# A graph layer on one core: the slot rows of the edge sort get 28 slots in four column classes, and a tile one scatter

**Trace summary.** How to read it: one execution, slowest core, us unless ns; L and a number is a source line. 1 busy time by engine, 2 the same in 40 slices (tenths; PEclk the granted TensorE clock), 3 DMA queues, 4 the chain that set the end, 5 groups by cost and what they waited for, 6 DMA issues and landing times. The chain is left out here.

```text
span 3382.2 us, 84536 instructions
## 1 busy us (share of the span) xinstructions
PE 2608.3 (77%) x31883; PEld 2329.5 (69%) x31883; DVE 2679.4 (79%) x5331; ACT 1232.4 (36%) x2518; POOL 2177.0 (64%) x1893
## 2 busy tenths in 40 slices
PE   6951787788877877787888878787878788599990
PEld 6950666677766776677777767776667677499980
DVE  9973987787878778777888787787778888588884
ACT  7962433333433333333333333333333343201000
POOL 7317777777777777777777777777777774100002
PEclk8565888888988888888888888888888898899995
DMA  8023333333333333333333333333333333355631
GB/s 319 19 79 84 88 102 102 94 98 95 103 93 99 95 104 92 101 96 99 93 100 102 93 93 100 101 96 101 93 103 93 100 103 84 123 229 227 248 149 14
DMA packets 154076, 372.72 MB, mean 110 GB/s; under 512 B 84768, under 2 KB 84768, under 8 KB 150112
## 3 DMA queue, kind: packets, MB, share of 16 engines
q1 hardware_dynamic: 81188, 197.13, 17.2%
q0 software_dynamic: 69504, 164.37, 16.7%
q10 hardware_dynamic: 3004, 5.90, 0.5%
HBM read 261.83 MB, written 105.43 MB: 109 GB/s over the span
## 5 line engine op out<-in xcount | busy, mean ns | idle before, releaser
L657 POOL DMA_INDIRECT slot<-table,gidx x1616 | 1807.9, 1119 | 611.4 <-issue 608.4
L752 PEld LDWEIGHTS route<-parts,oh_r 128*128 128x128 bf16 x16160 | 1057.0, 97 | 64.1 <-issue 60.4
L752 PE MATMUL route<-parts,oh_r 128*128 128x148 bf16 x16160 | 1085.8, 227 | 2.0 <-DVE parts L1097 2.0
L987 DVE TENSOR_SCALAR oh_r<-iota_r,spot 128x1280 bf16<-128x1280 f16 x1616 | 787.4, 558 | 77.8 <-PE route L752 54.3
L803 ACT ACTIVATE routed<-route 128x444 bf16<-128x444 f32 (+1 forms) x808 | 374.5, 476 | 603.3 <-PE route L752 593.3
L766 PE MATMUL sums_f<-slot,oh_d 128*128 128x144 bf16 x1616 | 190.8, 300 | 488.7 <-DMA slot<-table,gidx 457.1
L766 PEld LDWEIGHTS sums_f<-slot,oh_d 128*128 128x128 bf16 x1616 | 167.9, 159 | 528.0 <-issue 459.1
L1426 PE MATMUL acc<-rows,onehot 128*128 128x147 bf16 x4080 | 330.7, 244 | 37.9 <-DVE onehot L1409 37.8
L1426 PEld LDWEIGHTS acc<-rows,onehot 128*128 128x128 bf16 x4080 | 330.5, 175 | 38.2 <-issue 38.2
L712 PEld LDWEIGHTS pwin<-win,oh_t 128*128 128x128 bf16 x4848 | 265.0, 117 | 131.9 <-issue 115.6
L1068 DVE TENSOR_TENSOR prod<-slot,got 128x256 f32<-128x256 f32 x202 | 84.4, 418 | 317.7 <-ACT parts L863 317.7
(11 more groups left out here) (222 smaller groups left out, 2857.3 us busy)
## 6 DMA issues: line engine op xcount, KB each, us to landing
rows<-perm SPq DMA_DIRECT2D x26, 2960.0 KB, 10.4
oh_t<-dst_row SPq DMA_DIRECT2D x101, 512.0 KB
attr<-in_edge_attr SPq DMA_DIRECT2D x101, 320.0 KB
slot<-table,gidx POOLq DMA_INDIRECT x1616
perm<-zeros SPq DMA_DIRECT2D x28, 740.0 KB
perm<-routed,sidx POOLq DMA_INDIRECT x202, 3.4
table<-tab SPq DMA_DIRECT2D x3, 676.0 KB, 5.5
weight_t<-weights SPq DMA_DIRECT2D x101, 8.0 KB
```

Source lines behind the costliest of these rows:

```text
L657: e.indirect_dma_start(out=slot[:, s, g, :], out_offset=None, in_=table0, in_offset=bass.IndirectOffsetOnAxis(ap=gidx[:, s, g:g + 1], axis ...
L752: mm = e.matmul(route[:, phase % 2, RC * (j - a):RC * (j - a + 1)], oh_r[:, GR * g + q, j, :], parts[:, s % 2, GR * g + q, :], start=(q == ...
L987: oh = e.tensor_scalar(oh_r[:, c], iota_r[:, :, :], spot[:, s % 2, c:c + 1], None, ALU.is_equal)
```

**Old kernel.**

| | before |
|---|---|
| time, median of 3 (lowest to highest) | 3371.99 us (3371.41 to 3380.54) |
| profiled execution: time, span | 3384.29 us, 3382.2 us |
| granted TensorE clock, mean | 0.851 |
| busy: TensorE, VectorE, ScalarE, GpSimd | 2608.3, 2679.4, 1232.4, 2177.0 us |
| moved by DMA | 372.72 MB, mean 110 GB/s |

**Task.**

```python
x = layernorm(x + segment_sum(x[src] * norm[:, None], dst))        # first layer
gate = silu(edge_attr @ W1.T + b1) @ W2.T + b2                     # 40 -> 48 -> 48
gate = gate + sum(emb[z[src]] * (emb[z[dst]] @ adaptW.T), -1)
msg = gate * x[dst] * (cw * node_vec[dst])[:, None]                # cw: cosine cutoff
agg = segment_sum(msg, src) / clip(segment_sum(node_vec[dst], src), 1e-8)
out = layernorm(x + layernorm(x + agg) * gamma + beta)
```

**Modification.** A tile is one unit instead of two groups. Its 16 columns form four classes of four; a row has 28 slots, seven for each class, so a column is matched against 7 slots and not 10 (112 routing matmuls for a tile, not 160). There are 51 buckets of 128 places with room for 248 rows each. A tile writes 128 rows of 8,288 bytes with one scatter, where it wrote two times 128 rows of 2,960 bytes. The scan that counted a group's columns is gone; matmuls over shifted columns take its place, in two banks. `sums` moves into a bank of `pwin`, so the picks wait for the sums to be taken. The final stage has one load and 56 matmuls over 124 lanes for each bucket.

```diff
-NB = (NP2 + 1) // 2
+NB = NP2
+HB = NB + NB % 2
-R = 10
+CC = 4
+CLASSES = G // CC
+S = 7
+R = CLASSES * S
+HS = R // 2
-CAP = 1024
-CLEAR = 768
+CAP = 248
+CLEAR = 200
+TP = CAP // 2
-PHASES = ((0, 3), (3, 6), (6, 8), (8, 10))
+PHASES = tuple((a, min(a + 3, HS)) for a in range(0, HS, 3))
...
                     def scatter(i, s):
                         t = U * i + s
                         e.wait_ge(sx, t + 1)
-                        wait_apart(e, rows_ok, NPH * NG * (t + 1), passed)
-                        for g in range(NG):
-                            e.indirect_dma_start(out=perm, out_offset=bass.IndirectOffsetOnAxis(
-                                ap=sidx[:, s, g:g + 1], axis=0), in_=routed[:, s % 2, g, :], in_offset=None
-                                ).then_inc(scattered[s % 2], 16)
+                        wait_apart(e, rows_ok, 2 * NPH * (t + 1), passed)
+                        e.indirect_dma_start(out=perm, out_offset=bass.IndirectOffsetOnAxis(
+                            ap=sidx[:, s:s + 1], axis=0), in_=routed[:, s % 2, :], in_offset=None
+                            ).then_inc(scattered[s % 2], 16)
...
+                                e.wait_ge(taken, min(U * i + s + 4, NT) if isinstance(i, int) else U * i + s + 4)
...
-                        e.matmul(flat, lowered[:, :], oh_b[:, :, :], start=True, stop=False, skip_group_check=True)
-                        e.matmul(flat, ones16[:, :], upto[:, :, :], start=False, stop=False, skip_group_check=True)
...
+                        for a, b in rank_banks:
+                            of, mine = ranks_of[:, a:b, :], oh_b[:, a:b, :]
+                            e.matmul(of, lowered[:, :], mine, start=True, stop=False, skip_group_check=True)
+                            for k in range(1, CC):
+                                e.matmul(of.rearrange(by_class, q=CC)[:, :, k:CC], ones16[:, :],
+                                         mine.rearrange(by_class, q=CC)[:, :, 0:CC - k], start=False, stop=False,
+                                         skip_group_check=True)
...
                                 for j in range(a, b):
-                                    for q in range(GR):
-                                        mm = e.matmul(route[:, phase % 2, RC * (j - a):RC * (j - a + 1)],
-                                                      oh_r[:, GR * g + q, j, :], parts[:, s % 2, GR * g + q, :],
-                                                      start=(q == 0), stop=(q == GR - 1))
+                                    k, slot_of = divmod(HS * m + j, S)
+                                    for c in range(CC * k, CC * (k + 1)):
+                                        mm = e.matmul(route[:, (NPH * m + phase) % 2, RC * (j - a):RC * (j - a + 1)],
+                                                      oh_r[:, c, slot_of, :], parts[:, s % 2, c, :],
+                                                      start=(c == CC * k), stop=(c == CC * k + CC - 1))
...
-                        wait_apart(e, marked, t + 1, passed)
-                        e.tensor_tensor_scan(upto[:, :, :].rearrange("p b q -> p (b q)"),
...
-                            e.dma_start(rows[:, s].rearrange("p a c -> p (a c)"),
-                                        perm[CAP * b:CAP * (b + 1), :].rearrange("(p a) c -> p (a c)", p=P)
-                                        ).then_inc(rows_in[s], 16)
+                            e.dma_start(rows[0:TP, b % RS].rearrange("p a c -> p (a c)"),
+                                        perm[CAP * b:CAP * (b + 1), :].rearrange("(p a) c -> p (a c)", p=TP)
+                                        ).then_inc(rows_in[b % RS], 16)
...
                             for c in range(COLS):
-                                mm = e.matmul(acc[:, h % 2, 0:3 * MW], onehot[:, h % 2, :, c],
-                                              rows[:, s, c, 0:3 * MW], start=(c == 0), stop=(c == COLS - 1))
+                                mm = e.matmul(acc[:, b % 2, 0:3 * MW], onehot[0:TP, b % 2, :, c],
+                                              rows[0:TP, b % RS, c, 0:3 * MW], start=(c == 0), stop=(c == COLS - 1))
                             mm.then_inc(used, 1)
```

More of the change, by code:

```diff
@@ L38 @@
 ROW = R * RC
-CAP = 1024
-CLEAR = 768
-CLEAR_LAST = 256
-AB = CAP // P
-ROW_SHARE = 6554.0
+CAP = 248
+CLEAR = 200
+CLEAR_EDGE = 152
+TP = CAP // 2
+ROW_SHARE = float(-(-65536 // S))
 SPARE = NB * CAP
-PERM = SPARE + NT * NG * P
+PERM = SPARE + NT * P
 EX = EM + 3 * C // 2
@@ L55 @@
 OR = 3
-DEEP = 2047
+DEEP = 2048
 def bc_mid(ap, n):
@@ L148, in build @@
         fixed = sb("fixed", [P, NP2, 3, EM + 1], BF16)
-        rstart_t = sb("rstart_t", [NB + 1, NG, NT])
-        delta_t = sb("delta_t", [NB + 1, NG, NT])
-        rstart16 = sb("rstart16", [P, NB, NG], BF16)
+        rstart_t = sb("rstart_t", [NB + 1, NT])
+        delta_t = sb("delta_t", [NB + 1, NT])
+        rstart16 = sb("rstart16", [P, NB], BF16)
         near = sb("near", [P, 1], I32)
@@ L202, in build @@
             near_1 = sb("near_1", [P, NP2], F32, ph)
[L203 to L208, removed]
+            rows_i = sb("rows_i", [P, NB], I32, ph)
+            rows_f = sb("rows_f", [P, NB], F32, ph)
+            rows16 = sb("rows16", [P, NB], BF16, ph)
+            goes_on = sb("goes_on", [P, NB], F32, ph)
+            run_r = sb("run_r", [P, NB], F32, ph)
+            edges_f = sb("edges_f", [P, NB], F32, ph)
             first_b = sb("first_b", [P, NB], F32, ph)
[L210 to L213, removed]
+            spare_g = sb("spare_g", [P, 1], F32, ph)
+            at_row = sb("at_row", [P, NB + 1], F32, ph)
+            rstart = sb("rstart", [P, NB + 1], F32, ph)
+            delta = sb("delta", [P, NB + 1], F32, ph)
             bad = sb("bad", [P, 1], F32, ph)
             bad16 = sb("bad16", [P, 1], BF16, ph)
+            over16 = sb("over16", [P, 1], BF16, ph)
             ok = sb("ok", [P, 4], F32, ph)
@@ L222, in build @@
             turned_f = ps("turned_f", [NB + 1, 2, 512], F32, ph)
-            tot = tot_bank[:, 0:NG * 2 * NB].rearrange("p (g b) -> p g b", b=2 * NB)
+            tot = tot_bank[:, 0:CLASSES * HB].rearrange("p (k b) -> p k b", b=HB)
             cum, all_rows = (sums[:, k, 0:NB] for k in range(2))
             parts = tab[:, :, 2 * EM:EM + EX].bitcast(BF16)
-            FILLS_LAST = -(-(CAP - CLEAR_LAST) // (CAP - CLEAR))
+            cleared = [CAP * b + CLEAR for b in range(NB)]
+            cleared += [CAP * b + CLEAR - (CAP - CLEAR) * (k + 1) for b in (0, NB - 1)
+                        for k in range(-(-(CLEAR - CLEAR_EDGE) // (CAP - CLEAR)))]
             (src_in, dst_in, wl, x_in, types_in, tready, tstored, types_got, qready, wz, io, blank, filled, keyed,
@@ L255, in _ @@
                     e.wait_ge(blank, 1)
[L256 to L262, removed]
+                    e.dma_start(table0[NODE_ROWS:NODE_ROWS + P, :], zeros[:, 0:2 * EX].bitcast(F32)).then_inc(filled, 16)
+                    for first in cleared:
+                        e.dma_start(perm[first:first + CAP - CLEAR, :].rearrange("a c -> (a c)").rearrange(
+                            "(p c) -> p c", p=P), zeros[:, :]).then_inc(filled, 16)
                     e.wait_ge(types_got, 16 * NP2)
@@ L334, in count @@
                                      start=False, stop=False, skip_group_check=True)
-                        by_group = by_col[:, s % OR].rearrange("p (g q) b -> p g q b", q=GR)
-                        for q in range(GR):
-                            mm = e.matmul(tot[0:NT], band[:, bass.ds(NT - 1 - t, NT)], by_group[:, :, q, :],
+                        by_class = by_col[:, s % OR].rearrange("p (k q) b -> p k q b", q=CC)
+                        for q in range(CC):
+                            mm = e.matmul(tot[0:NT], band[:, bass.ds(NT - 1 - t, NT)], by_class[:, :, q, :],
                                           start=False, stop=False, skip_group_check=True)
@@ L346, in _ @@
                     e.wait_ge(rows_ok, 1)
-                    for g in range(NG):
[L348 to L353, removed]
+                    e.matmul(cum[0:NT], before16[0:NT, 0:NT], rows16[0:NT, :], start=True, stop=True)
+                    e.matmul(all_rows, ones16[0:NT, :], rows16[0:NT, :], start=True, stop=True).then_inc(cum_ok, 1)
                     e.wait_ge(rows_set, 1)
                     for k, of in enumerate((rstart, delta)):
-                        for g in range(NG):
-                            mm = e.transpose(turned_f[:, k, NT * g:NT * (g + 1)], of[0:NT, g, :], ident[0:NT, 0:NT])
-                        mm.then_inc(rows_turned, 1)
+                        e.transpose(turned_f[:, k, 0:NT], of[0:NT, :], ident[0:NT, 0:NT]).then_inc(rows_turned, 1)
                     e.wait_ge(bad_ok, 1)
-                    e.matmul(faults[:, :], ones16[:, :], bad16[:, :], start=True, stop=True).then_inc(fault_ok, 1)
+                    e.matmul(faults[:, :], ones16[:, :], bad16[:, :], start=True, stop=False)
```

(161 more changed lines are left out.)

124 lines of the change are left out of this document (52 added, 72 removed).

**Forecast.** GpSimd's gathers and scatters were taken to bound the edge loop, and transfers to become the final stage's limit. Sum: 3372 - 154 + 15 - 20 - 55 - 7 = 3151; predicted 3150 us, 8 times in 10 between 3070 and 3250.

**Outcome.** Run time went up by 14.2%.

The time goes from 3377.12 us (3371.41 to 3380.54) to 3853.94 us (3848.38 to 3861.50), each the median of 8 runs: ratio 1.142, interval 1.140 to 1.143. The profiled execution took 3843.56 us with a span of 3841.5 us. The trace parts the 459 us between the two spans (3841.5 - 3382.2) cleanly. The first load of the final stage is issued at 2749.7 us, where it was at 2941.3, so everything up to it is 192 us shorter. From there to the end it takes 1091.8 us instead of 440.9, which is 651 us longer.

A forecast was written before the change was run, and what follows sets the result against it.

The forecast's parts named there:

- The step that failed: Final stage: loads at some 380 to 395 GB/s need 265 to 276 us, become the limit; stage gives back about 55 us.
- The strongest way to lose: Edge loop: scatter issue in proportion to bytes, 4.3 us a tile instead of 3.1; about 3434 us; slower overall: 0.07.
- one scatter less in each tile: Edge loop on GpSimd: a tile has one scatter, 101 x 1.53 us = 154 us less.
- a longer scatter: Edge loop: a row of 8,288 bytes instead of 2,960 may take longer to issue; 15 us allowed as a loss.
- shorter gathers: Edge loop: less VectorE work beside the gathers may shorten them a little; 20 us gain allowed, a guess.
- The saved routing matmuls and one-hots, the added ranking and the new wait: Edge loop: these savings and additions stay mostly hidden, as TensorE waits for the gathers, over 4 us in each tile.
- The forecast for it: Final stage: about 55 us back with transfers as the limit, plus about 7 us from first loads a third shorter.

**Why the prediction was wrong.**

**The main cause.** The change made the final stage's loads cover 124 lanes instead of 128, and such a load keeps only 4 of the 16 DMA engines busy. The trace after has a DMA share of 0.25 and 108 GB/s through nearly the whole stage, with four lines of a load in flight 97% of the time (2900 to 3500 us), so a bucket of 2.06 MB takes 19.0 us. The 51 of them take some 970 us of a stage of 1092 us, where the kernel before needed 441 for the stage. With buckets of 256 rows, and so loads over 128 lanes, and the rest of the change kept, the kernel took 3169.5 us instead of 3853.9. With the loads of the kernel before cut into 124 and 4 lanes and all else as it was, that kernel went from 3385.7 to 3821.8 us, at the same share of 0.25 and 109 GB/s.

**The step that failed.** The prediction said that the loads would run at some 380 to 395 GB/s, that the stage would be bound by them and give back about 55 us. The bound was right, the rate was not. It was read from loads over 128 lanes (379 GB/s at a share of 0.92, 244 at 0.62) and carried over to loads over 124 as if the lane count did not matter. At the real 108 GB/s the 104.8 MB of the stage take 970 us, not 265 to 276. The diff showed the new lane count, and the rows that the rate was read from had no load with one like it. A sign lay at the end of the trace before, where stores over 62 lanes ran at a share of 0.19 and 23 GB/s while TensorE, VectorE, ScalarE and GpSimd all stood idle (window, busy by engine, clock, DMA share, GB/s):

```profile
3340.00:3360.00 20.00, 0.00 (x0) 0.00 (x0) 0.00 (x0) 0.00 (x0) 0.00 (x0) 0.50 0.19 23
```

They move rows of 192 bytes, so the lanes are not all that differs, and no run parts the two.

**The strongest way to lose was sought in the wrong place.** It was named as a scatter that costs in proportion to its bytes, 4.3 us a tile. Between 1000 and 1600 us the scatter of rows 2.8 times as long took 1.36 us with its issue, against 1.53 before: GpSimd's time does not follow the bytes here.

**What held.** The edge loop is bound by GpSimd's issue of gathers and scatters, and one scatter less in each tile was forecast to give 154 us, with 15 off for a longer scatter and 20 on for shorter gathers, 159 in all. The first load of the final stage came 192 us earlier, so the term is some 30 us too small. Over the whole run the scatters, with GpSimd's idle time before them, went from 381 us for 202 to 216 us for 101, 165 less where 139 were forecast: the remaining scatter did not become longer. The gathers went from 2419 to 2395 us, 25 less where 20 had been guessed. That less VectorE work shortened them is plausible but was not tried. The saved routing matmuls and one-hots, the added ranking and the new wait were forecast to stay hidden, and did: between 1000 and 1600 us TensorE still waits 92.5 us for the gathers, where it waited 99.7.

**What the final stage gives without the fault.** The forecast for it was 62 us, the first loads included. With loads over 128 lanes it is 26 us (440.9 to 415.2). The loads then run at about 350 GB/s and a share of 0.87, below the 380 and more that was assumed, and take 311 us from the first to the last, while TensorE has gaps of its own: neither is full. The two errors outside the lanes, 33 us too little and 36 too much, nearly cancel, so it is in part luck that the kernel with that one repair, 3169.5 us, lies near the forecast of 3150.

**Half of the engines' rate can go without any engine resting.** The same bytes in two loads of 112 and 12 lanes kept all engines busy, share 0.98, but at 222 GB/s, and the kernel took 3338.4 us. Counting the engines alone had forecast 3140 to 3190. A line of 16,576 bytes took an engine 1.17 us, where it took 0.62 in the loads over 124 lanes and over 128. The loads of the kernel before, cut at lane 112, ran at 214 GB/s and a share of 1.01, so the new rows are not the cause. Nor is the lane count all of it: with the kernel before cut at lane 124, and 4 engines at work, lines took 1.43 us in the mean at the start of the stage and 0.88 later. What slows an engine is left open.

**What to carry to other kernels.**

When a change alters the number of lanes of a large transfer, work out its rate anew. A size chosen for capacity (248 rows) decided here how many DMA engines worked; rounding it up to 256 moved 3.2% more bytes and made the whole kernel 684 us faster. Read rate and share together: here a steady share of a quarter meant engines without work, while a share near one at half the usual rate meant that every engine was busy and each was slow.

**What the runs showed that was not expected.**

- 124 lanes: share 0.25, 108 GB/s, 27 GB/s for each of 4 engines, with old rows and new ones; slower at the start of the stage (58 and 86 GB/s until 3050 us with the old rows).
- Packets of 4 bytes for a load: 4 for 124 lanes; for two loads 28 for 112 and 12 lanes, 19 for 120 and 4. They fit the largest divisor up to 16 of each lane count.
- 112 lanes plus a rest: share 0.98 to 1.01, 214 to 222 GB/s, 13 to 14 GB/s for each engine. 120 lanes plus 4: share 0.91, 202 GB/s.
- 128 lanes: share 0.87, 350 GB/s, 25 GB/s for each engine while busy.
- A scatter's time on GpSimd did not grow with rows 2.8 times as long: 1.06 us after and 1.22 before between 1000 and 1600 us, without the 0.3 us of issue.
